# Alignment and feed-forward kernel: scans that take their first value from PSUM, and a skew of three rows

## The chip, the cores and the metric

The kernel runs on the 8 cores of one Trainium2 chip. Each core works on 2 of the 16 batch items and on its own copy of the feed-forward weights; nothing is exchanged. The metric is the device time of the slowest core in microseconds. The kernel before took 923.94 us (median of 3 runs, 922.82 to 924.34).

## What is computed

`x` and `ctx_1024` are 16 x 512 x 512 floats. Cut to what matters, per batch item:

```python
D = pairwise_euclidean(ctx, layernorm(x))       # 512 x 512
R[i, j] = D[i, j] + min(R[i-1, j], R[i, j-1], R[i-1, j-1])   # dynamic time warping, row by row
# walk back from (511, 511) to (0, 0): at each cell to the least of diagonal, up, left
expanded[j] += ctx[i]                           # for each cell (i, j) on the path
x = x + expanded
x = x + fp4_linear(silu(fp4_linear(z, w_gate)) * fp4_linear(z, w_up), w_down)   # z = layernorm(x)
```

`fp4_linear` rounds both operands to a 4-bit grid in blocks of 16 with one scale each. The weights are 1408 x 512, 1408 x 512 and 512 x 1408.

## The kernel before, in words

The program has four stages. *Distances* (0 to 63 us of the profiled execution) computes D and stores it to a table in device memory, skewed. *Forward* (63 to 377 us) computes R. *Backward* (381 to 680 us) finds the path. Then come a count by TensorE (8 us) and the *feed-forward* part (234 us).

The two recurrences cut the 512 columns into 32 bands of 16 columns. A band of one batch item is one partition, so 64 partitions work in parallel. Band g + 1 is `LAG` rows behind band g, so that the last column of a band can travel to its neighbour. A sweep therefore has `ROWS = S + LAG * (CB - 1)` = 512 + 4 x 31 = 636 rows, and the two sweeps use the same skew. `SLOTS` is ROWS rounded up to a multiple of 32. Rows go in chunks of 8 (`CH`), and q is the row's number in its chunk.

A forward row is two operations of VectorE. L543 writes the smaller of up and diagonal (`u`). The scan of L549 runs along 17 elements: state = min(state, u) + D. Element 0 of `u` holds the neighbour's last column. Its path is: TensorE multiplies the last column of two finished rows by a shift matrix into PSUM (L591, `edge`, two alternating banks); ScalarE copies this, with a bias that sets the first band's edge, into `u[:, at:at + 2, 0]` for the rows that are LAG later (L622, semaphore `placed`). Every second row VectorE waits for `placed`. The backward row is alike: L746 compares, L750 scans (f16, min then max), L790 is the shift on TensorE and L810 the copy on ScalarE.

VectorE also has the comparisons that turn R into direction codes: three operations over the 8 rows of the chunk before, after the scans of q = 1, 3 and 5 (`compare`), and in the backward sweep a product (L729) and a sum (L734).

The remaining places of both sweeps are *fills*, the preparation of the weights (`Weights.vector`): 34 units of 128 x 512 (or 128 x 384) weights, one started every four chunks, each through finding block maxima (L985), scales, dividing (L1005), masking (L1011), adding and subtracting a rounding constant (L1023, L1029) and scaling (L1036), in pieces of 64 or 128 columns. `FREE` lists 13 places in a chunk: one between L543 and the scan of each row (position 2q) and one after the scan (2q + 1) except at q = 1, 3, 5. Not every place is filled in every chunk. TensorE transposes the finished units (L1075, f32), one matmul behind each edge matmul in one chunk of four, and ScalarE evacuates them. In two more matmuls per chunk, L580 and L582 (`turn`), TensorE makes differences of the direction codes. All engines run their instructions in program order, and all order between engines is by the semaphore waits written out in the code.

L543 and L746 wait for `row_done`; those of even rows have the wait for `placed` ahead of it. The scan waits for `min_done` (`nv_done` backward), and at q = 7 forward also for the table's load.

Of the kernel before, what the change touches and what calls it, by code (L numbers as in the profile page):

```python
# [21 lines left out]
ALU = mybir.AluOpType  # L22
# [13 lines left out]
LAG = 4  # L36
# [411 lines left out]
class Rings:  # L448
# [33 lines left out]
def late_groups(chunk):  # L482

    return [g for g in range(CB - 1) if (S + LAG * g) // CH == chunk]


def recurrence(nc, es, block, table, rings, kr, gr, late, codes_ready, path_room, c, fill, stored):


    def sem(name):  # L490
# [6 lines left out]
    (min_done, row_done, shifted, placed, over_done, above_done, codes_done, turns_summed, turns_kept) = (  # L497
        sem(n) for n in ("min_done", "row_done", "shifted", "placed", "over_done", "above_done", "codes_done",
# [14 lines left out]
    def compare(dve, chunk, step):  # L513

        r0, u0, rows = chunk % NCH * CH, chunk % 2 * CH, rows_of(chunk)
        left, h = R[:, r0:r0 + rows, 0:CW], chunk % 2
        if step == 0:
            dve.wait_ge(codes_done, chunk)  # L520
            nc.vector.tensor_tensor(over[:, 0:rows, ::-1], left, u[:, u0:u0 + rows, 1:1 + CW],
                                    ALU.is_ge).then_inc(over_done, 1)
        elif step == 1:

            if chunk > 1:
                dve.wait_ge(turns_summed, chunk - 1)
            nc.vector.tensor_tensor(above[:, h, 0:rows, CW + 1:1:-1], left, R[:, r0:r0 + rows, 1:1 + CW],
                                    ALU.is_gt).then_inc(above_done, 1)
        else:
            dve.wait_ge(over_done, chunk + 1)  # L530
            dve.wait_ge(above_done, chunk + 1)
            nc.vector.tensor_tensor(kr[:, chunk * CH:chunk * CH + rows, :], over[:, 0:rows, :],
                                    above[:, h, 0:rows, 2:CW + 2], ALU.add).then_inc(codes_done, 1)

    @block.vector
    def _(dve):
        dve.wait_ge(d_loaded[0], 16)
        dve.wait_ge(placed, 1)
# [34 lines left out]
    def _(pe):  # L573
# [11 lines left out]
        for chunk in range(CHUNKS_):  # L585
            for pair in range(CH // 2):
                s, r = chunk * CH + 2 * pair + 1, (chunk * CH + 2 * pair + 1) % BODY
                if s < ROWS:
                    pe.wait_ge(row_done, s + 1)
                    pe.wait_ge(placed, s // 2)  # L590
                    nc.tensor.matmul(edge[:, (s // 2) % 2, 0:2], c["shift_right"][0:PD, 0:PD],  # L591
                                     R[:, r - 1:r + 1, CW], start=True, stop=True).then_inc(shifted, 1)
# [6 lines left out]
    def _(act):  # L599
        act.sem_inc(placed, 1)  # L600

        def after(group):

            act.wait_ge(codes_done, (S + LAG * group) // CH + 1)
# [69 lines left out]
class PathRoom:  # L674
# [13 lines left out]
    def clear(self, pool, gr):  # L688
        for t, v in ((self.N[:, :, :], 0.0), (self.nv[:, :, :], 0.0), (self.red[:, :], 0.0),
# [7 lines left out]
def path(nc, es, block, kr, gr, codes_ready, room, c, out_counts, fill, early, x, ctx_in):  # L697


    def sem(name):  # L700
# [5 lines left out]
    (nv_done, row_done, shifted, placed, x_done, sum_done, cnt_ready, cnt_out) = (  # L706
        sem(n) for n in ("nv_done", "row_done", "shifted", "placed", "x_done", "sum_done", "cnt_ready", "cnt_out"))
# [9 lines left out]
    def _(dve):  # L717
        dve.wait_ge(start_ready, CLEARED)

        def counts(chunk, step):  # L720
# [5 lines left out]
            if step == 0:  # L726
                if chunk:
                    dve.wait_ge(sum_done, chunk)
                nc.vector.tensor_tensor(X[:, 0:rows, :], N[:, lo:lo + rows, 0:1 + CW], gr[:, slot:slot + rows, :],  # L729
                                        ALU.mult).then_inc(x_done, 1)  # L730
            else:
                dve.wait_ge(x_done, chunk + 1)
# [8 lines left out]
        dve.wait_ge(placed, skipped // 2)  # L741
        for done in range(skipped, SLOTS):
# [17 lines left out]
            if q % 2 and done + 1 < SLOTS:  # L760

                dve.wait_ge(placed, (done + 1) // 2)
# [8 lines left out]
    def _(pe):  # L771
# [12 lines left out]
        for chunk in range(CHUNKS_):  # L784
            for pair in range(CH // 2):
# [3 lines left out]
                pe.wait_ge(placed, done // 2)  # L789
# [9 lines left out]
    def _(act):  # L799
# [4 lines left out]
        act.sem_inc(placed, 1)  # L804

        def place(done):
            act.wait_ge(shifted, done // 2 + 1)

            d0 = (BODY - 1 - done - LAG) % BODY
            nc.scalar.activation(nv[:, d0 % (2 * CH):d0 % (2 * CH) + 2, 0], edge[:, (done // 2) % 2, 0:2], ACT.Identity,  # L810
                                 bias=c["one_edge"][0:PD, 0:1]).then_inc(placed, 1)

        for chunk in range(CHUNKS_):
            for pair in range(CH // 2):
                place(chunk * CH + 2 * pair + 1)
# [88 lines left out]
class Weights:  # L904
# [4 lines left out]
    def __init__(self, nc, es, w_gate, w_up, w_down, c):  # L909
# [3 lines left out]
        def sem(name):  # L913
# [4 lines left out]
        (self.loaded, self.largest, self.divisor, self.scale_ready, self.inverse, self.normal, self.masked,  # L918
         self.raised, self.added, self.rounded, self.scaled_ready, self.turned, self.hi, self.low,
         self.kept) = (sem(n) for n in (  # L920
             "loaded", "largest", "divisor", "scale", "inverse", "normal", "masked", "raised", "added", "rounded",
             "scaled", "turned", "hi", "low", "kept"))
# [41 lines left out]
    def vector(self, dve, chunk, position):  # L964
# [13 lines left out]
        if now:  # L978
            w, n, g, k, before, pieces = now
            q, nb = self.q[n], k * P // FP4  # L980
            if slot < pieces:
                if slot == 0:
# [3 lines left out]
                                        apply_absolute_value=True).then_inc(self.largest[n], 1)  # L986
            elif slot == 9:
                dve.wait_ge(self.largest[n], before + pieces)
                nc.vector.tensor_scalar(q["div"][:, 0:nb], q["max"][:, 0:nb], (1 + 2.0 ** -23) / 6.0, 1e-12,
                                        ALU.mult, ALU.max).then_inc(self.divisor[n], 1)  # L990
            elif slot == 10:
                nc.vector.tensor_scalar(q["scale"][:, 0:nb], q["max"][:, 0:nb], WS / 6.0, WS * 1e-12,
                                        ALU.mult, ALU.max).then_inc(self.scale_ready[n], 1)
            elif slot > 10:
                half = slice((slot - 11) * nb // 2, (slot - 10) * nb // 2)
                dve.wait_ge(self.divisor[n], g + 1)
                nc.vector.reciprocal(q["inv"][:, half], q["div"][:, half]).then_inc(self.inverse[n], 1)

        now = self.unit(chunk, 1)
        if now:  # L1000
            w, n, g, k, before, pieces = now
            q = self.q[n]
            if slot < pieces:
                dve.wait_ge(self.inverse[n], 2 * g + 2)
                nc.vector.tensor_tensor(blocks(q["a"], slot), blocks(self.raw[n], slot), spread(q["inv"], slot),  # L1005
                                        ALU.mult).then_inc(self.normal[n], 1)
            elif pieces <= slot < pieces + k:
                i = slot - pieces
                at = slice(i * P, (i + 1) * P)
                dve.wait_ge(self.normal[n], before + 2 * i + 2)  # L1010
# [3 lines left out]
        for place in (6, 7):  # L1014
            now = self.unit(chunk, place)
            if now:
# [3 lines left out]
                if slot < 12 and i < pieces:  # L1020
                    at = slice(i * PIECE, (i + 1) * PIECE)
                    dve.wait_ge(self.raised[n], g * 4 + 4)
                    nc.vector.tensor_tensor(q["a"][:, at], q["a"][:, at], q["p"][:, at],  # L1023
                                            ALU.add).then_inc(self.added[n], 1)
                elif slot < 12 and i < 2 * pieces:
                    i -= pieces
                    at = slice(i * PIECE, (i + 1) * PIECE)
                    dve.wait_ge(self.added[n], before + i + 1)
                    nc.vector.tensor_tensor(q["a"][:, at], q["a"][:, at], q["p"][:, at],  # L1029
                                            ALU.subtract).then_inc(self.rounded[n], 1)  # L1030
# [8 lines left out]
    def scalar(self, act, chunk, pair):  # L1039
# [21 lines left out]
        if now and 1 <= pair < 3:  # L1061
            w, n, g, k, before, _ = now
            first, last = (pair - 1) * 2, min(pair * 2, k)
            act.wait_ge(self.low[n], g * 2 + pair)
# [3 lines left out]
    def tensor(self, pe, chunk, pair):  # L1068
# [9 lines left out]
        if now and 1 <= pair < 3:  # L1078
            w, n, g, k, before, _ = now
            first, last = (pair - 1) * 2, min(pair * 2, k)  # L1080
            pe.wait_ge(self.hi[n], g * 2 + pair)
# [585 lines left out]
```

## Time and profile before

| | us |
|---|---|
| median of 3 runs | 923.94 |
| the profiled execution, its own time | 923.79 |
| its span on the slowest core (cores 920.0 to 922.1) | 922.1 |
| busy: VectorE | 805.7 (87%) |
| busy: TensorE matmul | 571.4 (62%) |
| busy: ScalarE | 378.9 (41%) |
| busy: GpSimd | 93.1 (10%) |
| forward sweep, first to last scan | 313.5 |
| backward sweep, first to last scan | 299.0 |
| feed-forward | 234.1 |

A duration in the profile goes from an operation's recorded start to its completion; the next operation of the same engine can start before that, when nothing makes it wait. So a sequence is read by the distances between starts, and a dependency by the distance from an operation's start to that of the one that waits for it.

### The profile page before, as it was taken

To read this page: it belongs to the slowest core of one execution; us is meant where nothing else is said; L and a number is where in the kernel's file an instruction comes from. 1 tells how busy PE (TensorE), PEld (TensorE's weight loads), DVE (VectorE), ACT (ScalarE), POOL (GpSimd) and SP (SyncE) were. 2 spreads that over 40 slices of the span, in tenths; PEclk is the share of its full clock that TensorE was granted. 3 is DMA by queue.
4 is the path that set the end of the run, shared out by engine and by line. 5 is a ranking of instruction groups with operands and counts; after the bars stand their busy time and mean duration, and the time that the engine had idled before them with its cause. 6 is when DMAs were issued, how large, how long until landed. Compare 5 with 4: busy or idle time off the path is not lost. (4 is left out here: it accounts for less than half of the span.)

```text
span 922.1 us, 14597 instructions; the slowest of 8 cores (920.0 to 922.1 us)
## 1 busy us (share of the span) xinstructions
PE 571.4 (62%) x3024; PEld 341.9 (37%) x3024; DVE 805.7 (87%) x4916; ACT 378.9 (41%) x1168; POOL 93.1 (10%) x108
## 2 busy tenths in 40 slices
PE   4934666666676666443434343432246979999997
PEld 2413444444444444332323232321132435445553
DVE  6869999999999999999999999888867897887894
ACT  2834454454545465644444444432311222323331
POOL 3320000000000000000000000000004363321221
PEclk9965555555555555555555555555556989999999
DMA  7372211111111112200000000000001000000000
GB/s 238 36 63 34 32 20 33 21 30 23 20 33 20 33 22 44 79 12 21 12 21 12 20 21 1 1 1 0 1 26 44 12 12 23 23 12 13 12 12 23
DMA packets 85814, 25.82 MB, mean 28 GB/s; under 512 B 76128, under 2 KB 76640, under 8 KB 85664
## 3 DMA queue, kind: packets, MB, share of 16 engines
q1 hardware_dynamic: 85728, 24.90, 13.4%
q14 instruction: 59, 0.48, 0.3%
q8 instruction: 27, 0.44, 0.2%
HBM read 19.66 MB, written 5.23 MB: 27 GB/s over the span
## 5 line engine op out<-in xcount | busy, mean ns | idle before, releaser
L591 PE MATMUL f_edge<-f_R,shift_right 64*64 64x2 f32 x636 | 117.8, 253 | 128.4 <-DVE f_R L549 127.9
L790 PE MATMUL b_edge<-b_N,shift_left 64*64 64x2 f16 x320 | 67.1, 210 | 181.9 <-DVE b_N L750 180.7
L591 PEld LDWEIGHTS f_edge<-f_R,shift_right 64*64 64x64 f32 x636 | 90.5, 201 | 180.5 <-DVE f_R L549 176.2
L810 ACT ACTIVATE b_nv<-b_edge,one_edge 64x2 f16<-64x2 f32 x320 | 84.3, 264 | 177.2 <-PE b_edge L790 177.2
L622 ACT ACTIVATE f_u<-f_edge,big_edge 64x2 f32<-64x2 f32 x318 | 82.0, 258 | 162.5 <-PE f_edge L591 162.0
L790 PEld LDWEIGHTS b_edge<-b_N,shift_left 64*64 64x64 f16 x320 | 39.7, 124 | 226.8 <-DVE b_N L750 225.3
L750 DVE TENSOR_TENSOR_SCAN b_N<-b_nv,b_N 64x17 f16<-64x17 f16 x636 | 116.0, 182 | 7.7 <-issue 0.2
L1512 PE MATMUL m_gu<-wgu,m_xT 128*128 128x512 f16 (+1 forms) x576 | 121.6, 369 | 0.7 <-ACT m_xT L1260 0.7
L746 DVE TENSOR_TENSOR b_nv<-kr,b_N 64x16 f16<-64x16 f16 x636 | 101.4, 159 | 20.4 <-DVE b_N L750 1.5
L543 DVE TENSOR_TENSOR f_u<-f_R 64x16 f32<-64x16 f32 x636 | 104.6, 164 | 15.7 <-ACTq L600 5.7
L549 DVE TENSOR_TENSOR_SCAN f_R<-f_u,f_Dr 64x17 f32<-64x17 f32 x636 | 114.2, 180 | 2.2 <-issue 0.5
L1075 PE MATMUL p_turn<-ident,p_scaled 128*128 128x128 f32 x264 | 105.0, 501 | 0.0
L1512 PEld LDWEIGHTS m_gu<-wgu,m_xT 128*128 128x128 f16 x576 | 56.7, 100 | 58.8 <-issue 4.9
L1194 POOL TENSOR_TENSOR m_pa<-columns,m_first 128x512 f32<-128x512 f32 x7 | 7.3, 1042 | 626.4 <-DVE m_path L1404 626.4
L1075 PEld LDWEIGHTS p_turn<-ident,p_scaled 128*128 128x128 f32 x264 | 66.1, 310 | 5.1 <-issue 3.3
L1546 PE MATMUL m_dn<-wd,m_hT 128*128 128x512 f16 x264 | 60.0, 387 | 0.0
L1036 DVE TENSOR_TENSOR p_scaled<-p_a,p_scale 128x64 f32<-128x64 f32 x264 | 55.0, 210 | 0.3 <-issue 0.3
L1029 DVE TENSOR_TENSOR p_a<-p_a,p_p 128x64 f32<-128x64 f32 x264 | 54.3, 206 | 0.1
L1005 DVE TENSOR_TENSOR p_a<-p_raw,p_inv 128x64 f32<-128x64 f32 x264 | 53.9, 204 | 0.0
L1023 DVE TENSOR_TENSOR p_a<-p_a,p_p 128x64 f32<-128x64 f32 x264 | 53.8, 204 | 0.0
L985 DVE TENSOR_REDUCE p_max<-p_raw 128x4 f32<-128x64 f32 x264 | 52.0, 199 | 0.3 <-issue 0.2
L1270 ACT ACTIVATE m_act<-m_gu 128x512 f32<-128x512 f32 (+1 forms) x24 | 13.5, 561 | 67.9 <-PE m_gu L1512 67.9
(179 smaller groups left out, 992.3 us busy)
## 6 DMA issues: line engine op xcount, KB each, us to landing
p_raw<-in_L_ffn_w_gate_dram SPq DMA_DIRECT2D x11, 256.0 KB, 3.7
p_raw<-in_L_ffn_w_up_dram SPq DMA_DIRECT2D x11, 256.0 KB, 4.3
f_Dr<-table SPq DMA_DIRECT2D x80, 32.0 KB, 2.5
d_xin<-in_x_dram SPq DMA_DIRECT2D x4, 512.0 KB, 8.2
table<-d_s SPq DMA_DIRECT2D x8, 256.0 KB, 6.4
m_craw<-in_ctx_dram SPq DMA_DIRECT2D x2, 1024.0 KB, 7.4
m_xin<-in_x_dram SPq DMA_DIRECT2D x8, 256.0 KB, 2.6
p_raw<-in_L_ffn_w_down_dram SPq DMA_DIRECT2D x8, 256.0 KB, 2.6
```

The source lines that it names most:

```text
L543: nc.vector.tensor_tensor(u[:, r % (2 * CH), 1:1 + CW], R[:, (r - 1) % BODY, 1:1 + CW], R[:, (r - 1) % BODY, 0:CW], ALU.min).then_inc(min_ ...
L549: nc.vector.tensor_tensor_scan(R[:, r, 0:1 + CW], u[:, r % (2 * CH), :], Dr[:, r, :], BIG, ALU.min, ALU.add).then_inc(row_done, 1)
L591: nc.tensor.matmul(edge[:, (s // 2) % 2, 0:2], c["shift_right"][0:PD, 0:PD], R[:, r - 1:r + 1, CW], start=True, stop=True).then_inc(shifte ...
L622: nc.scalar.activation(u[:, at:at + 2, 0], edge[:, (s // 2) % 2, 0:2], ACT.Identity, bias=c["big_edge"][0:PD, 0:1]).then_inc(placed, 1)
L746: nc.vector.tensor_tensor(nv[:, rho % (2 * CH), 1:1 + CW], kr[:, SLOTS - 1 - done, :], N[:, (rho + 1) % BODY, 0:CW], ALU.is_le).then_inc(n ...
L750: nc.vector.tensor_tensor_scan(N[:, rho, 0:1 + CW], nv[:, rho % (2 * CH), :], N[:, (rho + 1) % BODY, 0:1 + CW], 1.0, ALU.min, ALU.max).the ...
L790: nc.tensor.matmul(edge[:, (done // 2) % 2, 0:2], c["shift_left"][0:PD, 0:PD], N[:, rho:rho + 2, CW], start=True, stop=True).then_inc(shif ...
L810: nc.scalar.activation(nv[:, d0 % (2 * CH):d0 % (2 * CH) + 2, 0], edge[:, (done // 2) % 2, 0:2], ACT.Identity, bias=c["one_edge"][0:PD, 0: ...
L1036: nc.vector.tensor_tensor(blocks(self.scaled[n], i), blocks(q["a"], i), spread(q["scale"], i), ALU.mult).then_inc(self.scaled_ready[n], 1)
L1075: self.nc.tensor.matmul(self.pt[n][:, pair, :], self.scaled[n][:, pair * P:(pair + 1) * P], self.c["ident32"][:, :], start=(pair == 0), st ...
L1512: last = nc.tensor.matmul(p_gu[side][(t + i) % 2][:, 0:k * P], xT[:, t % 2, a, kk, :], wgu[:, w, kk, o:o + k * P], start=(kk == 0 and a == ...
L1546: last = nc.tensor.matmul(p_dn[:, :], hT[:, a, kk, :], wd[:, w, kk, :], start=(kk == 0 and a == 0 and w == 0), stop=(kk == FT - 1 and a == 1))
```

## The change

`LAG` is 3 instead of 4: 605 rows in 608 slots instead of 636 in 640. ScalarE's copies of the edge (L622, L810) and the semaphore `placed` are gone. The scan takes its initial value from the edge in PSUM, a [64, 1] operand, instead of a constant; element 0 of `u` keeps BIG, element 0 of D's ring is filled with the first band's edge, and `nv` starts as ones. Every second row VectorE waits for `shifted` after L543 (L746), ahead of the fill between it and the scan. The wait on the table's load moves from the scan to the fill behind it. Waits and increments between VectorE operations that other operations already lie between are dropped in `compare`, `counts` and the fills; two waits in the weights' path ask for both halves at once instead of one.

```diff
-LAG = 4
+LAG = 3
@@ Rings.fill
         self.nc.gpsimd.tensor_copy(self.R[:, BODY - 1, 0:1], c["zero_edge"][0:PD, :]).then_inc(self.filled, 1)
+        first = c["big_edge"][0:PD, :].rearrange("p (r o) -> p r o", o=1).to_broadcast([PD, BODY, 1])
+        self.nc.gpsimd.tensor_copy(self.Dr[:, :, 0:1], first).then_inc(self.filled, 1)
@@ recurrence, VectorE
             nc.vector.tensor_tensor(u[:, r % (2 * CH), 1:1 + CW], R[:, (r - 1) % BODY, 1:1 + CW],
                                     R[:, (r - 1) % BODY, 0:CW], ALU.min).then_inc(min_done, 1)
+            e = s - LAG
+            if e >= 0 and e % 2 == 0:
+                dve.wait_ge(shifted, e // 2 + 1)
             fill.vector(dve, chunk, 2 * q)
-            if q == CH - 1 and chunk + 1 < CHUNKS_:
-                dve.wait_ge(d_loaded[(chunk + 1) % NCH], (chunk + 1) // NCH * 16 + 16)
             dve.wait_ge(min_done, s + 1)
             nc.vector.tensor_tensor_scan(R[:, r, 0:1 + CW], u[:, r % (2 * CH), :], Dr[:, r, :],
-                                         BIG, ALU.min, ALU.add).then_inc(row_done, 1)
+                                         edge[:, e // 2 % 2, e % 2:e % 2 + 1] if e >= 0 else BIG,
+                                         ALU.min, ALU.add).then_inc(row_done, 1)
             if q in CODE_ROWS and chunk:
                 compare(dve, chunk - 1, CODE_ROWS.index(q))
             else:
+                if q == CH - 1 and chunk + 1 < CHUNKS_:
+                    dve.wait_ge(d_loaded[(chunk + 1) % NCH], (chunk + 1) // NCH * 16 + 16)
                 fill.vector(dve, chunk, 2 * q + 1)
-            if q % 2 and s + 1 < ROWS:
-
-                dve.wait_ge(placed, (s + 1) // 2)
@@ recurrence, ScalarE
-                s = chunk * CH + 2 * pair + 1
-                if s < ROWS:
-                    act.wait_ge(shifted, s // 2 + 1)
-                    at = (s - 1 + LAG) % (2 * CH)
-                    nc.scalar.activation(u[:, at:at + 2, 0], edge[:, (s // 2) % 2, 0:2], ACT.Identity,
-                                         bias=c["big_edge"][0:PD, 0:1]).then_inc(placed, 1)
@@ path, VectorE
+            e = done - LAG
+            if e % 2 == 0:
+                dve.wait_ge(shifted, e // 2 + 1)
             fill.vector(dve, CHUNKS_ + chunk, 2 * q)
             dve.wait_ge(nv_done, done + 1)
             nc.vector.tensor_tensor_scan(N[:, rho, 0:1 + CW], nv[:, rho % (2 * CH), :],
-                                         N[:, (rho + 1) % BODY, 0:1 + CW], 1.0,
+                                         N[:, (rho + 1) % BODY, 0:1 + CW],
+                                         edge[:, e // 2 % 2, 1 - e % 2:2 - e % 2] if done > skipped else
+                                         c["one_edge"][0:PD, :],
                                          ALU.min, ALU.max).then_inc(row_done, 1)
...
-            if q % 2 and done + 1 < SLOTS:
-
-                dve.wait_ge(placed, (done + 1) // 2)
@@ Weights.vector, one of several
-                    dve.wait_ge(self.rounded[n], before + i + 1)
-                    if g:
+                    if g and i == 0:
                         dve.wait_ge(self.turned[n], before // 2)
```

## Rows read from the trace of the kernel before

**Rows 1.** Windows by scan line, forward then backward: stretch, us, VectorE busy, PEclk, DMA, GB/s.
```profile
63.38:376.92 313.54, 114.01 (x636) 0.50 0.20 33
300.31:315.99 15.68, 5.74 (x33) 0.50 0.16 27
...
380.80:679.84 299.04, 115.86 (x635) 0.50 0.04 11
396.16:411.25 15.09, 5.75 (x33) 0.50 0.06 18
608.06:658.84 50.78, 21.06 (x112) 0.50 0.00 1
```

**Rows 2.** Timeline of VectorE, backward without fills: start us, duration us, engine, line, operation.
```profile
619.36 0.19 DVE L750 TENSOR_TENSOR_SCAN b_N<-b_nv,b_N 64x17 f16<-64x17 f16 x1
619.65 0.16 DVE L746 TENSOR_TENSOR b_nv<-kr,b_N 64x16 f16<-64x16 f16 x1
619.84 0.19 DVE L750 TENSOR_TENSOR_SCAN b_N<-b_nv,b_N 64x17 f16<-64x17 f16 x1
620.06 0.17 DVE L746 TENSOR_TENSOR b_nv<-kr,b_N 64x16 f16<-64x16 f16 x1
620.26 0.19 DVE L750 TENSOR_TENSOR_SCAN b_N<-b_nv,b_N 64x17 f16<-64x17 f16 x1
```

**Rows 3.** Timeline of VectorE, forward with fills and a comparison.
```profile
301.68 0.17 DVE L549 TENSOR_TENSOR_SCAN f_R<-f_u,f_Dr 64x17 f32<-64x17 f32 x1
301.77 0.26 DVE L527 TENSOR_TENSOR f_above<-f_R 64x128 f16<-64x128 f32 x1
301.96 0.17 DVE L543 TENSOR_TENSOR f_u<-f_R 64x16 f32<-64x16 f32 x1
302.05 0.20 DVE L985 TENSOR_REDUCE p_max<-p_raw 128x4 f32<-128x64 f32 x1
302.18 0.18 DVE L549 TENSOR_TENSOR_SCAN f_R<-f_u,f_Dr 64x17 f32<-64x17 f32 x1
302.28 0.19 DVE L985 TENSOR_REDUCE p_max<-p_raw 128x4 f32<-128x64 f32 x1
302.39 0.17 DVE L543 TENSOR_TENSOR f_u<-f_R 64x16 f32<-64x16 f32 x1
```

**Rows 4.** Timeline of all engines, forward, behind the transposes of a unit.
```profile
303.02 0.37 PE L591 MATMUL f_edge<-f_R,shift_right 64*64 64x2 f32 x2
...
303.60 0.79 PE L1075 MATMUL p_turn<-ident,p_scaled 128*128 128x128 f32 x2
...
304.32 0.37 PE L591 MATMUL f_edge<-f_R,shift_right 64*64 64x2 f32 x2
...
304.63 0.80 PE L1075 MATMUL p_turn<-ident,p_scaled 128*128 128x128 f32 x2
...
304.73 0.26 ACT L622 ACTIVATE f_u<-f_edge,big_edge 64x2 f32<-64x2 f32 x1 [1.04 <-PE f_edge L591]
...
305.02 0.17 DVE L543 TENSOR_TENSOR f_u<-f_R 64x16 f32<-64x16 f32 x1
...
305.35 0.37 PE L591 MATMUL f_edge<-f_R,shift_right 64*64 64x2 f32 x2
```

**Rows 5.** Groups by line and by source line (the last two: duration ns min/median/max).
```profile
L230 DVE TENSOR_TENSOR d_zT<-d_pz,d_zT 128x512 f16<-128x512 f32 x8 | 5.1, 686 | 1.2 <-ACT d_zT L311 1.2
L255 DVE TENSOR_TENSOR d_er<-d_er,d_rs 128x512 f32<-128x512 f32 x8 | 5.4, 681 | 1.3 <-POOL d_er L376 1.3
L668 DVE TENSOR_TENSOR m_cparts<-m_craw,m_cparts 128x128 f16<-128x128 f32 x16 | 4.2, 263 | 0.0
L1404 DVE SCALAR_TENSOR_TENSOR m_path<-columns,m_last,m_pa 128x128 f16<-128x128 f32 x4 | 1.1, 348 | 0.0
L1364 DVE TENSOR_SCALAR m_z<-m_x,m_mv,m_rstd x8: 546/1254/1258, 697.1 to 855.0; 128x512 f32<-128x512 f32 x8
L872 DVE TENSOR_SCALAR m_qx_p<-m_qx_p x9: 294/419/427, 701.3 to 862.6; 128x512 f32<-128x512 f32 x7, 128x256 f32<-128x256 f32 x2
```

More of the change, by code:

```diff
@@ L482, in late_groups @@
 def late_groups(chunk):
-    return [g for g in range(CB - 1) if (S + LAG * g) // CH == chunk]
+    return [g for g in range(CB - 1) if (S + LAG * g + LAG - 1) // CH == chunk]
 def recurrence(nc, es, block, table, rings, kr, gr, late, codes_ready, path_room, c, fill, stored):
@@ L496, in recurrence @@
     turns = es.enter_context(nc.psum_tensor("f_turns", [PD, CH, 1 + CW], F32))
-    (min_done, row_done, shifted, placed, over_done, above_done, codes_done, turns_summed, turns_kept) = (
-        sem(n) for n in ("min_done", "row_done", "shifted", "placed", "over_done", "above_done", "codes_done",
+    (min_done, row_done, shifted, above_done, codes_done, turns_summed, turns_kept) = (
+        sem(n) for n in ("min_done", "row_done", "shifted", "above_done", "codes_done",
                          "turns_summed", "turns_kept"))
@@ L519, in compare @@
         if step == 0:
-            dve.wait_ge(codes_done, chunk)
-            nc.vector.tensor_tensor(over[:, 0:rows, ::-1], left, u[:, u0:u0 + rows, 1:1 + CW],
-                                    ALU.is_ge).then_inc(over_done, 1)
+            if chunk == CHUNKS_ - 1:
+                dve.wait_ge(codes_done, chunk)
+            nc.vector.tensor_tensor(over[:, 0:rows, ::-1], left, u[:, u0:u0 + rows, 1:1 + CW], ALU.is_ge)
         elif step == 1:
@@ L529, in compare @@
         else:
-            dve.wait_ge(over_done, chunk + 1)
-            dve.wait_ge(above_done, chunk + 1)
+            if chunk >= CHUNKS_ - 2:
+                dve.wait_ge(above_done, chunk + 1)
             nc.vector.tensor_tensor(kr[:, chunk * CH:chunk * CH + rows, :], over[:, 0:rows, :],
@@ L537, in _ @@
         dve.wait_ge(d_loaded[0], 16)
-        dve.wait_ge(placed, 1)
         for s in range(ROWS):
@@ L589, in _ @@
                     pe.wait_ge(row_done, s + 1)
-                    pe.wait_ge(placed, s // 2)
                     nc.tensor.matmul(edge[:, (s // 2) % 2, 0:2], c["shift_right"][0:PD, 0:PD],
@@ L599, in _ @@
     def _(act):
-        act.sem_inc(placed, 1)
         def after(group):
-            act.wait_ge(codes_done, (S + LAG * group) // CH + 1)
+            act.wait_ge(codes_done, (S + LAG * group + LAG - 1) // CH + 1)
             codes = kr[:, S + LAG * group:S + LAG * (group + 1), :]
@@ L688, in clear @@
     def clear(self, pool, gr):
-        for t, v in ((self.N[:, :, :], 0.0), (self.nv[:, :, :], 0.0), (self.red[:, :], 0.0),
+        for t, v in ((self.N[:, :, :], 0.0), (self.nv[:, :, :], 1.0), (self.red[:, :], 0.0),
                      (gr[:, 0, 0:1], 0.0), (gr[:, 0, 1:1 + CW], 1.0)):
@@ L705, in path @@
     cnt = es.enter_context(nc.psum_tensor("b_cnt", [P, 2, NT, B], F32))
-    (nv_done, row_done, shifted, placed, x_done, sum_done, cnt_ready, cnt_out) = (
-        sem(n) for n in ("nv_done", "row_done", "shifted", "placed", "x_done", "sum_done", "cnt_ready", "cnt_out"))
+    (nv_done, row_done, shifted, x_done, sum_done, cnt_ready, cnt_out) = (
+        sem(n) for n in ("nv_done", "row_done", "shifted", "x_done", "sum_done", "cnt_ready", "cnt_out"))
     skipped = SLOTS - ROWS
@@ L726, in counts @@
             if step == 0:
-                if chunk:
-                    dve.wait_ge(sum_done, chunk)
                 nc.vector.tensor_tensor(X[:, 0:rows, :], N[:, lo:lo + rows, 0:1 + CW], gr[:, slot:slot + rows, :],
@@ L731, in counts @@
             else:
-                dve.wait_ge(x_done, chunk + 1)
+                if chunk == CHUNKS_ - 1:
+                    dve.wait_ge(x_done, CHUNKS_)
                 with nc.allow_low_precision(reason="whole numbers up to 2048"):
@@ L740, in _ @@
         dve.wait_ge(codes_ready, CB)
-        dve.wait_ge(placed, skipped // 2)
         for done in range(skipped, SLOTS):
@@ L788, in _ @@
                 pe.wait_ge(row_done, done + 1)
-                pe.wait_ge(placed, done // 2)
                 nc.tensor.matmul(edge[:, (done // 2) % 2, 0:2], c["shift_left"][0:PD, 0:PD],
@@ L803, in _ @@
             act.sem_inc(counted, skipped)
[L804 to L811, printed above, removed]
         for chunk in range(CHUNKS_):
             for pair in range(CH // 2):
-                place(chunk * CH + 2 * pair + 1)
                 fill.scalar(act, CHUNKS_ + chunk, pair)
@@ L917, in __init__ @@
         self.raw = [sb(f"raw{n}", [P, D]) for n in range(2)]
-        (self.loaded, self.largest, self.divisor, self.scale_ready, self.inverse, self.normal, self.masked,
-         self.raised, self.added, self.rounded, self.scaled_ready, self.turned, self.hi, self.low,
+        (self.loaded, self.normal, self.masked, self.raised, self.scaled_ready, self.turned, self.hi, self.low,
          self.kept) = (sem(n) for n in (
-             "loaded", "largest", "divisor", "scale", "inverse", "normal", "masked", "raised", "added", "rounded",
-             "scaled", "turned", "hi", "low", "kept"))
+             "loaded", "normal", "masked", "raised", "scaled", "turned", "hi", "low", "kept"))
     def room(self, es, wgu, wd):
@@ L985, in vector @@
                 nc.vector.tensor_reduce(q["max"][:, at], blocks(self.raw[n], slot), AX.X, ALU.max,
-                                        apply_absolute_value=True).then_inc(self.largest[n], 1)
+                                        apply_absolute_value=True)
             elif slot == 9:
-                dve.wait_ge(self.largest[n], before + pieces)
                 nc.vector.tensor_scalar(q["div"][:, 0:nb], q["max"][:, 0:nb], (1 + 2.0 ** -23) / 6.0, 1e-12,
-                                        ALU.mult, ALU.max).then_inc(self.divisor[n], 1)
+                                        ALU.mult, ALU.max)
             elif slot == 10:
                 nc.vector.tensor_scalar(q["scale"][:, 0:nb], q["max"][:, 0:nb], WS / 6.0, WS * 1e-12,
-                                        ALU.mult, ALU.max).then_inc(self.scale_ready[n], 1)
+                                        ALU.mult, ALU.max)
             elif slot > 10:
                 half = slice((slot - 11) * nb // 2, (slot - 10) * nb // 2)
-                dve.wait_ge(self.divisor[n], g + 1)
-                nc.vector.reciprocal(q["inv"][:, half], q["div"][:, half]).then_inc(self.inverse[n], 1)
+                nc.vector.reciprocal(q["inv"][:, half], q["div"][:, half])
         now = self.unit(chunk, 1)
@@ L1003, in vector @@
             if slot < pieces:
-                dve.wait_ge(self.inverse[n], 2 * g + 2)
                 nc.vector.tensor_tensor(blocks(q["a"], slot), blocks(self.raw[n], slot), spread(q["inv"], slot),
@@ L1009, in vector @@
                 at = slice(i * P, (i + 1) * P)
-                dve.wait_ge(self.normal[n], before + 2 * i + 2)
                 nc.vector.tensor_scalar(q["p"][:, at].bitcast(U32), q["a"][:, at].bitcast(U32), 0x7F800000, None,
@@ L1021, in vector @@
                     at = slice(i * PIECE, (i + 1) * PIECE)
-                    dve.wait_ge(self.raised[n], g * 4 + 4)
-                    nc.vector.tensor_tensor(q["a"][:, at], q["a"][:, at], q["p"][:, at],
-                                            ALU.add).then_inc(self.added[n], 1)
+                    if i == 0:
+                        dve.wait_ge(self.raised[n], g * 4 + 4)
+                    nc.vector.tensor_tensor(q["a"][:, at], q["a"][:, at], q["p"][:, at], ALU.add)
                 elif slot < 12 and i < 2 * pieces:
@@ L1027, in vector @@
                     at = slice(i * PIECE, (i + 1) * PIECE)
-                    dve.wait_ge(self.added[n], before + i + 1)
-                    nc.vector.tensor_tensor(q["a"][:, at], q["a"][:, at], q["p"][:, at],
-                                            ALU.subtract).then_inc(self.rounded[n], 1)
+                    nc.vector.tensor_tensor(q["a"][:, at], q["a"][:, at], q["p"][:, at], ALU.subtract)
                 elif slot < 12 and i < 3 * pieces:
                     i -= 2 * pieces
-                    dve.wait_ge(self.rounded[n], before + i + 1)
-                    if g:
+                    if g and i == 0:
                         dve.wait_ge(self.turned[n], before // 2)
@@ L1063, in scalar @@
             first, last = (pair - 1) * 2, min(pair * 2, k)
-            act.wait_ge(self.low[n], g * 2 + pair)
+            act.wait_ge(self.low[n], g * 2 + 2)
             nc.scalar.activation(self.to(w, 1, first, last), self.pt[n][:, first:last, :],
@@ L1080, in tensor @@
             first, last = (pair - 1) * 2, min(pair * 2, k)
-            pe.wait_ge(self.hi[n], g * 2 + pair)
+            pe.wait_ge(self.hi[n], g * 2 + 2)
             self.nc.tensor.matmul(self.pt[n][:, first:last, :], self.c["minus_ident"][:, :],
```

## The prediction

> **What bounds the kernel now.** I read the page's busy shares first: VectorE is busy 87% of the span and no other engine passes 62%. The chain of waits then names no line of the two recurrences with more than a small share, because their engine is never idle there, so the cost has to be read row by row. The windows by scan [rows 1] give the size: the forward recurrence takes 313.54 us for 636 scans, the backward one 299.04 us for 636 (the last starts as the window closes). What remains of the span of 922.1 us (63.4 ahead, 3.9 between, 8.2 of counting and 234.1 of feed-forward) holds no line whose work the change alters, except the fills named below.
>
> The timeline of a backward stretch without fills shows the bare row [rows 2]: the elementwise operation (L746) starts, 0.19 to 0.20 us later the scan, and 0.22 us after that the next L746. Each needs the one in front complete (L746 lasts 0.16, the scan 0.19). That is 0.42 us a row, of latency and not of throughput. Every second row the step from scan to L746 is 0.29 instead of 0.22. There L746 has two waits, `placed` and `row_done`. `placed` is long met (it asks for the result of the pair before the last), so the 0.07 us is the price of having a second wait. Eight rows by this are 4 x 0.42 + 4 x 0.49 = 3.64; 14 such chunks took 50.78 us, 3.63 each [rows 1].
>
> With fills the forward row is bounded by issue too [rows 3]: L543, 0.09, fill, 0.13, scan, 0.10, second fill, 0.11, L543: 0.43, and in most rows 0.44. With a comparison over 128 f32 elements the scan-to-scan time is 0.50: 0.09 + 0.19 + 0.09 + 0.13, and the second wait is beneath it.
>
> **The change, part by part.**
>
> *Fewer rows.* LAG 3 instead of 4 makes 512 + 3 x 31 = 605 rows instead of 636 in each direction. At 0.493 and 0.470 a row this alone is 15.3 + 14.6 = 29.9 us.
>
> *Waits taken from L543 and L746.* Of eight forward rows (q = 0 to 7, time from one scan to the next), now: four even ones at 0.44 with one at 0.49 for its wait on the table's load, together 1.81; q 1 and 3 with f32 comparisons 1.02; q 5 and 7 about 0.51 each. That is 3.85 a chunk; the four chunks of rows 1 took 15.68, or 3.92, and the rest is a stall that I come to. After: q 1 and 3 stay (issue bounds them), q 5 falls to somewhere between 0.44 and 0.51 (it does a 128-element f16 operation; I take 0.45), the wait on the load moves off q 6, and q 7 keeps two waits in three chunks of four, as the fill to which the load's wait is now given is empty there (0.49 on average). Sum 3.72. Backward, filled chunks are 15.09 / 4 = 3.77; after, the sums of q 1, 5 and 7 fall from about 0.50 to 0.44, q 3 with its 136-element reduction stays: 3.58. In the backward chunks without fills the saved wait comes back: the new `shifted` wait and `nv_done` both stand before the scan. I leave these at 3.63.
> The Trainium skill, "VectorE: DVE Perf Modes", section on the DRAIN, says that a semaphore after each operation costs nothing extra and that the count of operations is to be cut, not that of semaphores. By it the waits would return 0 and the forecast would be 22 us longer. The trace agrees for one wait and not for two [rows 2].
>
> *Semaphores taken from the fills.* Waits that were met long before and alone on their instruction return nothing in rows bound at 0.44; the doubled ones (L1036) are worth under 1 us in all, an estimate from the 0.07 of [rows 2] where issue doesn't cover it.
>
> *ScalarE's operation taken out.* The chain ran over TensorE and ScalarE and had four rows of time. Now it is scan, TensorE, VectorE in three rows less a fill. Forward: the matmul starts about 0.23 after the scan's start and the reader 0.41 after that (304.32 to 304.73 [rows 4]). With 0.03 to take up and 0.13 from fill to scan that is 0.80, against 0.94 to 1.1 for two rows. ScalarE's work was beside VectorE's, so nothing is saved but the one stall below.
>
> *TensorE behind the weights' transposes.* In one chunk of four, each edge matmul has an f32 transpose (L1075) behind it: 304.32 edge, 304.63 transpose, 305.35 next edge, 1.03 us a pair against VectorE's 0.94, and the two matmuls of `turn` add 0.27 (edge 303.02, its transpose 303.60: 0.58 behind it and not 0.31): 4.39 us a chunk. VectorE waited until 305.02 for the copy of 304.73; that is the 0.28 per four chunks (15.68 - 4 x 3.85). With one row less of slack the stall would grow to 4.39 - 3.72 - 0.12 = 0.55 per four chunks, 10.4 us over 18.9 groups, if VectorE's chunk were 3.72. If the chunk grows to 4.36 (next point) it is gone.
>
> *The scan's initial value becomes a pointer.* It was the constant BIG or 1.0; now it is a [64, 1] column of `edge` in PSUM, read anew by all but a few scans. No operation of VectorE in the trace takes a pointer scalar from PSUM. The nearest rows [rows 5] take theirs from SBUF: L1404, two tensors of 128 elements and one pointer, 348 ns, against L668, the same size and type without one, about 263: +85 ns. L1364, one tensor and two pointers, at its quickest 546 against 419 (median of L872, the same form with constants): +127. That the operand lies in PSUM shows no price as a stream: L230 from PSUM 686, L255 from SBUF 681, both 512 elements. Bounds: 0 (were the pointer fetched beside the other streams) and 0.127. I take 0.08, near L1404, whose form (two tensors and a pointer) is the scan's. It goes wholly on the path: the scan starts only when L543/L746 has completed, its end releases the next one, and it also holds the engine longer where issue bounds. So each row pays it: 604 + 604 intervals x 0.08 = 96.6 us.
>
> *Sum.* Forward: 604 / 8 = 75.5 chunks x 3.72 = 280.9, and 2.3 for the irregular rest that 313.54 has over 79.4 x 3.92, is 283.2; with the pointers 331.5: +18 against 313.5. Backward: the last fill unit ends in chunk 63, so 63.6 chunks x 3.58 = 227.7, 10 x 3.63 = 36.3, 7.9 for the last two, which split the context between rows, and 2.5 irregular (both estimates of what 299.04 has beyond such chunks): 274.4; with pointers 322.7: +23.7. Together +41.8 on the profiled run's own 923.79 us (span 922.1), which is 0.15 under the median of 923.94: **966 us**.
>
> **The rivals.**
>
> *The pointer costs nothing* (0 to 0.02). For it: it comes from another memory than the two tensors, so its fetch could lie beside theirs. Against: L1404's +85. Then 923.8 - 30.3 - 24.6 + 10.4 of stall = **879 us**. This ends on the other side; it decides from a price of about 0.04 us per scan, where savings and price are equal. A partial overlap, 0.02 to 0.06, gives 900 to 941.
>
> *The PSUM pointer is dearer than an SBUF one.* At L1364's 0.127: 923.8 - 54.8 + 153.4 = **1022 us**. For it nothing but that row; against it L230.
> The Trainium skill, "VectorE: DVE Perf Modes", section on the TRN2 errata, gives PSUM sources a fixed 120 cycles where SBUF has 58, at 0.96 GHz 65 ns more; an estimate from that page is 0.145 a scan and 1044 us.
>
> *The edge loop becomes the pace.* With rows at 0.52 the edge loop has 1.04 to 1.1 us and needs 0.88, so I expect it only behind the transposes and `turn`: at 0.3 to 0.5 us per four chunks in both directions, 12 to 19 us: about **981**, and the mechanism lies within the forecast's range.
>
> **How the numbers follow.** Pointer at 0.06 to 0.10, with or without edge stalls: 0.55, its own range 940 to 992. Dearer: 0.13. Free: 0.20. Partial overlap: 0.12, half of it below break-even. Faster by over 0.2% is then 0.25, slower 0.72, within 0.2% (what a measurement here can't tell from none) 0.03. The range must hold 8 in 10 and so reaches over both signs: 876 to 1000, leaving out the dear case and the tails.
>
> **What would show it.** The scan's mean duration (now 180 and 182 ns) near 260 in both directions and the bare row near 0.50 would confirm the pointer's price; 180 and 0.42 would refute it. The step from scan to L746 should be 0.22 plus the scan's lengthening in every row, with no alternation. TensorE's edge matmuls should stay, ScalarE's operations at L622 and L810 be gone, and VectorE idle ahead of fills be under 10 us. Forward 331 and backward 323 us by windows; feed-forward unchanged at 234. It would be wrong if the scan doesn't lengthen, or if the pointer is paid before the scan's recorded start, which shows in the gap and not in its duration.

## The result and the profile after

The changed kernel takes 945.77 us (median of 4 runs, 945.18 to 946.64), against 924.14 us for the kernel before in the runs beside it: a ratio of 1.0237, 95% interval 1.022 to 1.0255. It is slower by 21.6 us although it has 62 rows less. The forecast was 966 us, slower, in a range of 876 to 1000. In some executions below, the cores of one or both dies had a granted clock lower by about 0.02 and a longer span; the comparisons go by the executions, or where there was none by the cores, without that, called undisturbed.

The groups of the page of the changed kernel (columns: line, engine, operation, tiles, shapes, count | busy us, mean ns of one | idle before):

```profile
L744 DVE TENSOR_TENSOR_SCAN b_N<-b_nv,b_edge,b_N 64x17 f16<-64x17 f16 x604 | 148.7, 246 | 11.5 <-DVE b_nv L737 0.5
...
L551 DVE TENSOR_TENSOR_SCAN f_R<-f_u,f_edge,f_Dr 64x17 f32<-64x17 f32 x602 | 145.0, 241 | 3.5 <-DVE f_u L544 0.5
```

The scans lengthened from 180 and 182 ns to 241 and 246 (their lines are now L551 and L744; the elementwise operations are L544 and L737). `b_edge` and `f_edge` have come in as operands. The next fence has windows of the changed kernel by its scan lines, forward and then backward (stretch, us, VectorE busy, PEclk, DMA share, GB/s); it answers to [rows 1].

```profile
64.70:387.51 322.81, 145.27 (x604) 0.50 0.20 30
304.09:321.19 17.10, 7.73 (x32) 0.50 0.17 23
...
390.71:701.87 311.16, 148.64 (x605) 0.50 0.04 11
406.84:423.07 16.23, 7.80 (x32) 0.50 0.06 17
647.62:689.77 42.15, 20.17 (x80) 0.50 0.00 1
```

Forward went from 313.54 to 322.81 us and backward from 299.04 to 311.16: +9.3 and +12.1, which is all of the difference (span 922.1 to 943.8). The feed-forward part takes 233.8 us where it took 234.1. Four forward chunks took 17.10 where they took 15.68, and a backward chunk with fills 4.06 where it took 3.77. A backward chunk without fills takes 4.21 (42.15 / 10 for 80 scans) where it took 3.63.

The timeline of VectorE in such a stretch of the changed kernel, beside [rows 2]:

```profile
677.51 0.15 DVE L737 TENSOR_TENSOR b_nv<-kr,b_N 64x16 f16<-64x16 f16 x1
677.70 0.25 DVE L744 TENSOR_TENSOR_SCAN b_N<-b_nv,b_edge,b_N 64x17 f16<-64x17 f16 x1
677.98 0.16 DVE L737 TENSOR_TENSOR b_nv<-kr,b_N 64x16 f16<-64x16 f16 x1
678.25 0.25 DVE L744 TENSOR_TENSOR_SCAN b_N<-b_nv,b_edge,b_N 64x17 f16<-64x17 f16 x1
```

From scan to L737 it is 0.28 in every row now: 0.22 and the scan's own lengthening of 0.06. The alternation has moved to the other step: L737 to scan is 0.19 where the scan has one wait (677.51 to 677.70) and 0.27 where it has two, `shifted` and `nv_done` (677.98 to 678.25).

One more place, the timeline of the changed kernel's forward sweep behind a transpose:

```profile
308.25 0.24 DVE L551 TENSOR_TENSOR_SCAN f_R<-f_u,f_edge,f_Dr 64x17 f32<-64x17 f32 x1
...
308.36 0.37 PE L592 MATMUL f_edge<-f_R,shift_right 64*64 64x2 f32 x2
308.41 0.19 DVE L982 TENSOR_TENSOR p_a<-p_raw,p_inv 128x64 f32<-128x64 f32 x1
308.53 0.16 DVE L544 TENSOR_TENSOR f_u<-f_R 64x16 f32<-64x16 f32 x1
...
308.77 0.23 DVE L982 TENSOR_TENSOR p_a<-p_raw,p_inv 128x64 f32<-128x64 f32 x1
308.91 0.24 DVE L551 TENSOR_TENSOR_SCAN f_R<-f_u,f_edge,f_Dr 64x17 f32<-64x17 f32 x1
```

The edge's matmul starts at 308.36 and the fill that waits for it at 308.77, 0.24 behind L544 instead of 0.09. A stall of 0.15 is left, once in four chunks, where the prediction's sums had 0.28 for the kernel before.

### The profile page after: what moved, and what is told of

Same layout as the page of the kernel before. It is cut to its first block and busy times, and to the rows that moved or that the text cites. A ratio compares the mean times of both kernels' runs of the same rounds, so it can differ in the third digit from the quotient of the medians.

```text
span 943.8 us, 12177 instructions; the slowest of 8 cores (940.6 to 943.8 us)
## 1 busy us (share of the span) xinstructions
PE 563.7 (60%) x2968; PEld 334.9 (35%) x2968; DVE 837.8 (89%) x4772; ACT 231.1 (24%) x526; POOL 93.2 (10%) x109
## 5 line engine op out<-in xcount | busy, mean ns | idle before, releaser
L592 PE MATMUL f_edge<-f_R,shift_right 64*64 64x2 f32 x604 | 111.9, 253 | 146.5 <-DVE f_R L551 145.3
L782 PE MATMUL b_edge<-b_N,shift_left 64*64 64x2 f16 x304 | 63.8, 210 | 192.8 <-DVE b_N L744 189.0
L744 DVE TENSOR_TENSOR_SCAN b_N<-b_nv,b_edge,b_N 64x17 f16<-64x17 f16 x604 | 148.7, 246 | 11.5 <-DVE b_nv L737 0.5
L592 PEld LDWEIGHTS f_edge<-f_R,shift_right 64*64 64x64 f32 x604 | 85.9, 201 | 197.6 <-DVE f_R L551 193.8
L551 DVE TENSOR_TENSOR_SCAN f_R<-f_u,f_edge,f_Dr 64x17 f32<-64x17 f32 x602 | 145.0, 241 | 3.5 <-DVE f_u L544 0.5
L544 DVE TENSOR_TENSOR f_u<-f_R 64x16 f32<-64x16 f32 x605 | 96.7, 160 | 12.7 <-PEq L161 6.5
L737 DVE TENSOR_TENSOR b_nv<-kr,b_N 64x16 f16<-64x16 f16 x605 | 94.1, 156 | 7.3 <-ACTq L795 0.4
L612 ACT ACTIVATE gr<-f_turns,one 64x136 f16<-64x136 f32 x76 | 28.3, 373 | 223.4 <-PE f_turns L584 223.4
L1021 ACT ACTIVATE p_p<-p_p,minus_magic 128x256 f32<-128x256 f32 (+1 forms) x68 | 30.2, 492 | 32.9 <-DVE p_p L987 32.9
L1519 PEld LDWEIGHTS m_dn<-wd,m_hT 128*128 128x128 f16 x264 | 25.9, 99 | 30.6 <-issue 2.2
```

The costliest lines, as they stand in the source:

```text
L737: nc.vector.tensor_tensor(nv[:, rho % (2 * CH), 1:1 + CW], kr[:, SLOTS - 1 - done, :], N[:, (rho + 1) % BODY, 0:CW], ALU.is_le).then_inc(n ...
L782: nc.tensor.matmul(edge[:, (done // 2) % 2, 0:2], c["shift_left"][0:PD, 0:PD], N[:, rho:rho + 2, CW], start=True, stop=True).then_inc(shif ...
L1519: last = nc.tensor.matmul(p_dn[:, :], hT[:, a, kk, :], wd[:, w, kk, :], start=(kk == 0 and a == 0 and w == 0), stop=(kk == FT - 1 and a == 1))
```

## The experiments

The theories: **A**, a pointer scalar costs every scan a fixed time, and that time lies on the chain of the rows; **B**, the edge loop over TensorE, with three rows of skew, sets the pace; **C**, it is the reading of PSUM that costs; **D**, a wait that is long met costs nothing, so that the edits of the waits change nothing; **E**, with ScalarE's copy kept, three rows would do as well. Ten runs were made, three of them second runs of a kernel.

### Constant initial values again

```diff
-                                         edge[:, e // 2 % 2, e % 2:e % 2 + 1] if e >= 0 else BIG,
+                                         BIG,
...
-                                         edge[:, e // 2 % 2, 1 - e % 2:2 - e % 2] if done > skipped else
-                                         c["one_edge"][0:PD, :],
+                                         1.0,
```

> The changed kernel with one thing back: the scans' initial value is the constant BIG (1.0 backward) again, and the edge that TensorE writes to PSUM is waited for but read by nobody (this leaves out the passing of the edge between bands). Theory A, the pointer scalar as a fixed price on the path of every scan: the scans fall from 241 and 246 ns back to about 180, the bare row from 0.48 to 0.42 us, and 1208 x 0.064 = 77 us go, of which up to 10 come back as stalls behind TensorE's transposes: 869 to 880 us. Rival B, the edge loop over TensorE with three rows of skew sets the pace: the waits are all still there, so 935 us or more.

The four undisturbed cores of its profile spanned 867.0 to 870.8 us, and the quickest execution took 872.49. Run again:

> The changed kernel with constant initial values (leaves out the passing of the edge) once more, as half of the cores of its first run showed a lower clock; the others spanned 867 to 871 us. Theory A: 870 to 875 us against 945.8 of the changed kernel, 0.06 us per scan.

874.56 us (873.99 to 874.7), ratio to the kernel before 0.9467, interval 0.9452 to 0.9482. The page's groups of this kernel:

```profile
L744 DVE TENSOR_TENSOR_SCAN b_N<-b_nv,b_N 64x17 f16<-64x17 f16 x605 | 109.3, 181 | 11.4 <-DVE b_nv L737 0.5
...
L551 DVE TENSOR_TENSOR_SCAN f_R<-f_u,f_Dr 64x17 f32<-64x17 f32 x605 | 106.3, 176 | 3.4 <-DVE f_u L544 0.5
```

The scans are back at 176 and 181 ns, 65 ns less each than in the changed kernel, and 71.2 us are gone from 945.77, 0.059 per scan over 1208. Everything else of the change is in this kernel: the waits on `shifted`, the matmuls, the skew of three rows. A stands, and B falls as the cause of the loss. The edge loop does show in one place. 65 ns over 1208 scans are 78.5 us; some 7 of them come back as a longer stall behind the transposes (four forward chunks take 15.41 us, 1.69 less than 17.10, where 32 scans would give 2.08). The fill there waits for the edge's matmul:

```profile
314.54 0.16 DVE L544 TENSOR_TENSOR f_u<-f_R 64x16 f32<-64x16 f32 x1
...
314.66 0.37 PE L592 MATMUL f_edge<-f_R,shift_right 64*64 64x2 f32 x2
...
315.07 0.23 DVE L981 TENSOR_TENSOR p_a<-p_raw,p_inv 128x64 f32<-128x64 f32 x1 [0.37 <-PE f_edge L592]
```

The fill starts 0.53 behind L544; in the changed kernel it was 0.24 in the stretch shown above.

### A pointer to SBUF

```diff
-                                         edge[:, e // 2 % 2, e % 2:e % 2 + 1] if e >= 0 else BIG,
+                                         c["big_edge"][0:PD, 0:1] if e >= 0 else BIG,
...
+                                         c["one_edge"][0:PD, 0:1],
```

> The changed kernel with the scans' initial value read through a pointer from a constant column in SBUF and not from PSUM (leaves out the passing of the edge). Theory A, any pointer scalar costs this: scans at about 245 ns, 943 to 949 us. Rival C, the price is that of reading PSUM: the scans come back toward 180 ns and the time to 869 to 880 us. In between, say 905 us, would share the price between the two.

The six undisturbed cores of its profile spanned 933.9 to 938.9 us. Run again:

> The changed kernel with a pointer to a constant column in SBUF (leaves out the passing of the edge) once more, for the same reason; its undisturbed cores spanned 934 to 939 us. Theory A: 936 to 942 us, 4 to 10 us below the PSUM pointer: its scans were 4 ns shorter. Rival C (the price is PSUM's): it would have to be near 872 us.

939.88 us (939.45 to 941.34), ratio 1.0179, interval 1.0158 to 1.02. Its groups:

```profile
L744 DVE TENSOR_TENSOR_SCAN b_N<-b_nv,one_edge,b_N 64x17 f16<-64x17 f16 x605 | 145.6, 241 | 11.5 <-DVE b_nv L737 0.5
...
L551 DVE TENSOR_TENSOR_SCAN f_R<-f_u,big_edge,f_Dr 64x17 f32<-64x17 f32 x602 | 141.5, 235 | 3.5 <-DVE f_u L544 0.5
```

With the pointer in SBUF the scans take 235 and 241 ns: some 60 more than with a constant and 5 or 6 less than with the pointer in PSUM. The time is under the 943 to 949 us of the first expectation, which had taken the two pointers as equal, and within that of the second. Of the 71.2 us, 65.3 (939.88 - 874.56) belong to any pointer and 5.9 to its lying in PSUM. C falls as the main cause.

### Four rows of skew with the pointer

```diff
-LAG = 3
+LAG = 4
```

> The changed kernel with LAG = 4 again: 31 rows more in each direction at the changed rows' 0.53 and 0.51 us, with one row more of slack for the edge loop. Theory A: + 32 us less at most 3 for the stall behind the transposes: 974 to 979 us. Rival B, the shorter skew made the rows slower: the rows get quicker, and the time stays near 946 us or falls below.

The median of 993.24 us decides nothing, as no execution was undisturbed; the undisturbed cores in them spanned 968.0 to 971.6 us. Again:

> The changed kernel with LAG = 4 once more, as its first run showed a lower granted clock on all cores. Theory A: 974 to 979 us. Rival B, the shorter skew made the rows slower: near 946 us or below.

974.31 us (973.0 to 975.11), ratio 1.0538, interval 1.0522 to 1.0553. The skew of three rows is worth 28.5 us with these rows. A holds here too, at the lower end of its range, and B does not. But the shorter skew does cost a little. Backward, four rows of skew take 327.3 us against 311.16, and 31 rows at 0.51 are just that difference of 16. Forward they take 335.2 against 322.81, 12.4 us more where 31 rows at 0.53 would be 16.4. The difference shows in a window of four forward chunks (stretch, us, VectorE busy, PEclk, DMA share, GB/s):

```profile
301.06:317.96 16.90, 7.67 (x32) 0.50 0.17 24
```

That is 0.20 less than the 17.10 of the changed kernel, and 19 such groups make nearly 4 us. 0.15 of it is the stall behind the transposes shown above: in this window no fill starts more than 0.15 behind L544, where the changed kernel has one at 0.24.

### The kernel before with one wait moved

```diff
+            if s and s % 2 == 0:
+                dve.wait_ge(placed, s // 2)
             fill.vector(dve, chunk, 2 * q)
...
-            if q % 2 and s + 1 < ROWS:
-                dve.wait_ge(placed, (s + 1) // 2)
```

(and the same in the backward sweep)

> The kernel before with one edit: every second row's wait for the copied edge (placed) stands behind the elementwise operation, ahead of the fill, and not ahead of the elementwise operation, so that no instruction of a filled row has two waits. Skew of four rows, ScalarE's copies and constant initial values stay. Theory A: the second wait's 0.07 us goes where issue doesn't cover it: about 0.13 us of 79 forward chunks and 0.19 of 59 filled backward chunks, 21 us in all; in chunks without fills it only changes its place. 902 to 907 us. Rival D (a met semaphore wait costs nothing): 924 us.

The median of 927.2 us and the ratio of 1.0024 (0.9995 to 1.0053) decide nothing, as none of the twelve executions was undisturbed. The four undisturbed cores of its profile spanned 901.5 to 904.8 us where the kernel before spans 920.0 to 922.1. On core 2 (by source line: duration ns min/median/max, first and last start us):

```profile
L551 DVE TENSOR_TENSOR_SCAN f_R<-f_u,f_Dr x636: 173/178/188, 60.8 to 365.0; 64x17 f32<-64x17 f32 x159
...
L751 DVE TENSOR_TENSOR_SCAN b_N<-b_nv,b_N x636: 125/181/191, 368.9 to 659.1; 64x17 f16<-64x17 f16 x159
```

Forward takes 304.2 us and backward 290.2, against 313.5 and 299.0, with the same operations and the same durations. By these cores D falls; the next run, which has this edit and others to the waits, shows it with an interval.

### All edits of the waits, without pointer and shorter skew

The changed kernel with `LAG = 4`, constants, and ScalarE's copies:

```diff
-                dve.wait_ge(shifted, e // 2 + 1)
+                dve.wait_ge(placed, e // 2 + 2)
...
+                    nc.scalar.activation(u[:, pair_rows(at), 0], edge[:, (s // 2) % 2, 0:2], ACT.Identity,
+                                         bias=c["big_edge"][0:PD, 0:1]).then_inc(placed, 1)
```

> The changed kernel with everything of it but the two things under test: all its edits to the waits stay, while the skew is four rows again, ScalarE copies the edge into element 0 of u and nv as before, the scans' initial values are constants, and the wait on the copy (placed) stands where the change has its wait on shifted. Theory A: like the kernel before with the moved wait (its undisturbed cores spanned 901.5 to 904.8 us), and the waits dropped from comparisons and fills add 0 to 4 us: 898 to 905 us. Rival D, waits cost nothing: 924 us.

900.15 us (899.06 to 901.64), ratio 0.9733, interval 0.9717 to 0.9749. Its scans by source line:

```profile
L554 DVE TENSOR_TENSOR_SCAN f_R<-f_u,f_Dr x636: 130/178/188, 64.7 to 366.9; 64x17 f32<-64x17 f32 x159
...
L756 DVE TENSOR_TENSOR_SCAN b_N<-b_nv,b_N x636: 140/181/191, 370.7 to 657.0; 64x17 f16<-64x17 f16 x159
```

302.2 and 286.3 us. So the waits alone make the kernel 24 us faster; the change gives this away by the pointers. The sweeps are 2.0 and 3.9 us shorter than with the one wait moved. That part belongs to the other edits (the table's load, comparisons, `counts`, fills), which no run separates.

### Three rows of skew with ScalarE's copy

> The same with LAG = 3, so the skew of three rows with ScalarE's copy still in the loop and constant initial values. Theory A: the loop is then scan to matmul 0.23, matmul to copy 0.41, copy 0.29, fill to scan 0.13 = 1.06 us for two forward rows that otherwise need 0.93, and backward 0.92 for 0.90; forward 320 to 326 us and backward about 281: 917 to 926 us, that is, three rows don't pay with the copy in the loop. Rival E, the loop has time to spare: 62 rows less at 0.46 us, 872 to 878 us.

922.88 us (median), ratio of the undisturbed executions 0.9981, interval 0.9971 to 0.9991. Forward takes 329.0 us, above the 320 to 326 expected, and backward 281.1. The timeline of all engines, forward:

```profile
300.18 0.18 DVE L554 TENSOR_TENSOR_SCAN f_R<-f_u,f_Dr 64x17 f32<-64x17 f32 x1
...
300.41 0.37 PE L596 MATMUL f_edge<-f_R,shift_right 64*64 64x2 f32 x2
...
300.81 0.26 ACT L627 ACTIVATE f_u<-f_edge,big_edge 64x2 f32<-64x2 f32 x1 [0.42 <-PE f_edge L596]
300.91 0.16 DVE L547 TENSOR_TENSOR f_u<-f_R 64x16 f32<-64x16 f32 x1
...
301.11 0.23 DVE L1026 TENSOR_TENSOR p_a<-p_a,p_p 128x64 f32<-128x64 f32 x1
301.25 0.18 DVE L554 TENSOR_TENSOR_SCAN f_R<-f_u,f_Dr 64x17 f32<-64x17 f32 x1
```

The loop can be read off: scan 300.18, matmul 300.41, copy 300.81 to 301.07, fill 301.11, scan 301.25: 1.07 us for two rows, against 1.06 expected. Here the edge loop does set the pace, and E falls: three rows take 22.7 us more than four. This is worth keeping beside the changed kernel: with three rows, taking ScalarE out of the loop is what frees the rows from its pace, and the pointer was the means.

### The leftover double waits carried by another instruction

To the waits-only kernel:

```diff
+        if carry and not self.emitted:
+            n = self.carried = (getattr(self, "carried", -1) + 1) % 16
+            self.nc.vector.memset(self.carrier[:, n:n + 1], 0.0)
...
-                if q == CH - 1 and chunk + 1 < CHUNKS_:
+                load = q == CH - 2 and chunk + 1 < CHUNKS_
+                if load:
                     dve.wait_ge(d_loaded[(chunk + 1) % NCH], (chunk + 1) // NCH * 16 + 16)
```

> The kernel of the first run of this group (waits only, four rows) where a wait that would meet a scan without a fill in front of it is carried by a memset of one element, and the wait on the table's load is moved one row up to a filled place. Theory A: the second wait's 0.07 us goes from some 18 unfilled backward chunks (4 x 0.07 each, 5 us) and from about 60 forward chunks (0.07 each, 4 us): 890 to 896 us. If an instruction costs what a second wait costs, no difference from the waits-only kernel.

888.09 us (887.11 to 888.97), ratio 0.9606, interval 0.9592 to 0.962: 12.1 us below the waits-only kernel. That is more than the 9 I had summed, and below the expected range of 890 to 896: forward gave 4.6 us (expected 4) and backward 7.3 (expected 5). It computes the same as the kernel before and beats both kernels. VectorE's timeline, backward without fills:

```profile
620.29 0.19 DVE L757 TENSOR_TENSOR_SCAN b_N<-b_nv,b_N 64x17 f16<-64x17 f16 x1
...
620.52 0.15 DVE L750 TENSOR_TENSOR b_nv<-kr,b_N 64x16 f16<-64x16 f16 x1
620.62 0.06 DVE L979 MEMSET p_carrier<- 64x1 f32 x1
620.71 0.19 DVE L757 TENSOR_TENSOR_SCAN b_N<-b_nv,b_N 64x17 f16<-64x17 f16 x1
620.93 0.16 DVE L750 TENSOR_TENSOR b_nv<-kr,b_N 64x16 f16<-64x16 f16 x1
```

A whole extra operation of 0.06 us lies in the 0.19 that the scan waits for L750 anyway, and takes the wait with it: 620.29 to 620.71 is 0.42, the bare row. A backward chunk without fills in this kernel (the window by scan line):

```profile
589.16:592.57 3.41, 1.50 (x9) 0.50 0.00 0
```

In the waits-only kernel such a chunk takes 3.68 or 3.69 us, so each of its four second waits cost 0.07.

## Why the prediction was right, and where it was off

The direction was right, and for the reason given: the pointer's price exceeds what the rows and the waits save. The pieces by the runs: the waits alone 924.0 to 900.2, about -24; the pointers in place of ScalarE's copies, at four rows, +74 (974.3 - 900.2); three rows instead of four -28.5. That the time lies in the range says little, as 876 to 1000 also held the free pointer's 879. The scans' durations, the bare row and the two sweeps are what tell the rivals apart.

- **The pointer, 0.08 per scan.** This is the term that was mis-sized, and it makes nearly the whole miss of 20 us. Against the kernel before the scans lengthened by 61 and 64 ns: 604 x 0.061 + 604 x 0.064 = 75.5 us where I had put 96.6. With 75.5 the forecast's own sum is 945 us. I leaned on L1404 against L668 [rows 5], +85 ns. The other row there had two pointers for 127 ns, 64 each, and would have been the better guide, though that is seen only afterwards. Nothing in the runs tells why L1404 pays more than the scan. The measured price lies at the lower edge of the forecast's main branch (0.06 to 0.10); the sign would have turned near 0.04.
- **The sweeps.** That the corrected sum is within 1 us of the result is partly luck. Forward it gives 283.2 + 36.8 = 320.0 us and 322.8 were measured; backward 274.4 + 38.7 = 313.1 and 311.2. The two misses nearly cancel. (The two differences of the forecast's sum, 18.0 and 23.7, add up to 41.7 and not 41.8, which changes nothing.)
- **The rival of a free pointer**, 879 us, is what the first experiment made by hand: 874.6. The reasoning behind that number held, its stall behind the transposes included (290.2 and 271.8 us for the sweeps, against 293.6 and 274.4); its condition did not.
- **The rival of a dearer PSUM pointer.** There is a difference between PSUM and SBUF, but only of 5 or 6 ns per scan (SBUF 235 and 241, PSUM 241 and 246). The Trainium skill, "VectorE: DVE Perf Modes", section on the TRN2 errata, has 62 cycles more for a PSUM source, 65 ns. The scans do not agree, nor did L230 against L255 [rows 5] for streams; for this operand the measurement decides.
- **The second wait, 0.07.** Right. Moving it returned 9.3 us forward and 8.8 backward in the trace of one undisturbed core, and with the other edits 11.3 and 12.7, where I had 10.3 and 11.3 for the filled chunks. The Trainium skill, "VectorE: DVE Perf Modes", section on the DRAIN, found a semaphore after each operation to cost nothing extra. The runs agree for one wait on an instruction, as the fills and memsets that carry one show, and not for a second on the same instruction: moving that one wait alone took 18 us off.
- **Semaphores taken from the fills, under 1 us.** Too small by what shows backward. A filled backward chunk without its pointers is 4.06 - 8 x 0.064 = 3.55 us where I had 3.58, about 2 us over the sweep. Which of the dropped waits gives this is open.
- **Chunks without fills, left at 3.63.** Off by 0.07 each: 4.21 measured, less 8 x 0.064, is 3.70, and 3.68 or 3.69 were measured in the waits-only kernel. The two waits before the scan cost 0.08 (0.27 against 0.19), and I had carried over 0.07. This is under 1 us in all.
- **The stall behind the transposes, taken as gone.** 0.15 of it stays per four chunks, about 3 us; against four rows of skew the runs give 0.20. Forward chunks averaged 17.10 / 4 = 4.28 against my 4.36; with the pointer at 0.061 my sum gives 4.21 and the stall's 0.04 makes about half of the rest.
- **The edge loop as the pace**, 981 us, did not occur in the changed kernel beyond that stall. Its arithmetic (scan, matmul, reader, fill) was right to 0.01 us for the pair of rows read with the copy in the loop, though that sweep as a whole came out 3 us above its expected range.

## What to carry to other kernels

In this chain of small operations on one engine, an operand's kind and the number of waits on an instruction were priced like work: 0.06 us for a pointer scalar and 0.07 us for a second wait, against a row of 0.42. Before a hop over another engine is taken out of a loop, count how often its replacement is paid: with four rows of skew the copy ran beside the chain, with the pointer the chain itself paid, 1208 times. When several edits go in together, run each alone; the best kernel here that computes the result is one half of the change, with its idea of one wait per instruction carried to the end.

## What was not expected of the hardware

A one-element memset, put between two dependent operations only to take a wait, made the row faster than the bare second wait did (in the last experiment the scan starts 0.19 behind its producer; in the changed kernel, with two waits, 0.27; a chunk without fills took 3.41 us with the memsets and 3.68 with the second waits). And a pointer scalar that TensorE has just written to PSUM costs the scan only 5 or 6 ns more than one at rest in SBUF.
